# Stream mixing with three of its sixteen terms moved from TensorE to VectorE

## The chip, the cores and the metric

The kernel runs on one core of a Trainium2 chip. The metric is the device time of one execution in microseconds (us). TensorE (PE in the rows) multiplies matrices into PSUM banks, VectorE (DVE) and GpSimd (POOL) work elementwise, ScalarE (ACT) applies functions and scales, SyncE (SP) issues transfers. The engines run their own instruction streams and meet through semaphores.

## The reference, cut to what matters

The program is a block of four layers on 2048 rows of 512 numbers. The second layer normalises the rows, makes a 4x4 mixing matrix for each row from them, and mixes the row's four streams of 128 numbers. Only this mixing is touched by the change:

```python
x = x + jnp.tanh(g_ffn[0]) * _L0_ffn_ref(_layernorm(x, axis=-1), ...)
...
x_streams = x.reshape(B, T, n, C)                       # n = 4 streams of C = 128
x_pre = jnp.einsum('btnc,btn->btc', x_streams, H_pre)
y = x_pre @ W_branch
x_mixed = jnp.einsum('btij,btjc->btic', H_res, x_streams)
y_distributed = jnp.einsum('btc,btn->btnc', y, H_post)
return (x_mixed + y_distributed).reshape(B, T, nC)
```

Inside this function `x` is the normalised row. Each output stream i is a sum of four input streams j, each with its own weight for each row: sixteen terms in all.

## The kernel before, in words

The rows lie in SBUF as `x_all`, 16 tiles (t = 0 to 15) of 128 rows, one row to a partition. The stage of the change walks over the 16 tiles, with two buffers of everything (i = t mod 2). It begins and ends at a barrier of all engines. When it begins, `zz` holds the sixteen mixing weights of every row (already times tanh of the gate), and `pp` the four weights for `x_pre` and the four for `y`.

For each tile:

- VectorE's `norm` (L1280) subtracts the mean and scales by `rstd`; the result is the normalised tile `y2[:, i]` (called y in the rows), 128x512. It raises `y_rdy` (the semaphore is named c1_y).
- A per-row weight is applied by a matrix product with a diagonal matrix. GpSimd multiplies the identity by weights (L1241): `pre`, four diagonals in one instruction of 128x512, and `mixer`, the first eight diagonals (SHARE = 8) in one instruction of 128x1024. ScalarE makes the mixer's other eight with one instruction each (L1267).
- TensorE multiplies y by `pre` (4 products, L1221), then makes the 16 products of the mixing into one bank (L1229), four accumulated for each output stream, then one product with the branch matrix (L1233) on `xpT`, which ScalarE copies out of PSUM (L1271). The rows count two passes of a matmul for each product.
- VectorE's `update` waits for the mixing (`mix_done`), adds the bank to `x_all` (L1285), adds the branch with four weights (L1289, one 128x128 instruction a stream), then takes the new row statistics (L761, L763, L764). Then comes `norm` of tile t + 2.

The buffers order the work: GpSimd and ScalarE make the diagonals of tile t once the mixing of tile t - 2 is done; TensorE starts tile t when y and `pre` of tile t are there; y of tile t + 2 comes after the update of tile t. Each engine does its own instructions in the order of the program. On VectorE, `own.mark` counts an instruction when it is complete and `own.wait` waits for the last one counted; `own.link` does both.

Of the kernel before, what the change touches and what calls it, by code (L numbers as in the profile page):

```python
# [55 lines left out]
def flamingo_program(nc, x, ctx_kv, wq, wk, wv, wo, bo, rms_gain, gates, w24, base24, sig_gate, w_branch,  # L56
                     gate_w, bias, wgu, wd, consts, out):
    f32, f32r, i32 = mybir.dt.float32, mybir.dt.float32r, mybir.dt.int32
    ALU, ACT, AX = mybir.AluOpType, mybir.ActivationFunctionType, mybir.AxisListType.X

    ROWS, N = x.shape
    P = 128
# [9 lines left out]
    S = 4  # L72
# [13 lines left out]
    with ctx:  # L86
# [1115 lines left out]
        with ExitStack() as R:  # L1202
# [4 lines left out]
            names = ("c1_y", "pre_ready", "mixer_pool", "mixer_act", "xp_done", "xpT_ready", "mix_done", "yb_done", "mixed")  # L1207
            y_rdy, pre_ready, mixer_pool, mixer_act, xp_done, xpT_ready, mix_done, yb_done, mixed = (sem(n) for n in names)
            SHARE = 8

            with nc.Block() as block:  # L1211
                @block.tensor
                def _(pe):
                    def pair(u):
                        for i in range(2):
                            t = 2 * u + i
                            at_least(pe, y_rdy, t + 1)
                            at_least(pe, pre_ready, t + 1)
                            for j in range(S):

                                last = nc.tensor.matmul(psum[i][:, 0:P], y2[:, i, j * P:(j + 1) * P], pre[:, i, j, :],  # L1221
                                                        start=(j == 0), stop=(j == S - 1))
                            last.then_inc(xp_done, 1)
                            at_least(pe, mixer_pool, t + 1)
                            at_least(pe, mixer_act, t + 1)
                            at_least(pe, mixed, t - 1)
                            for k in range(S):
                                for j in range(S):
                                    last = nc.tensor.matmul(psum[4 + i][:, k * P:(k + 1) * P], mixer[:, i, S * k + j, :],  # L1229
                                                            y2[:, i, j * P:(j + 1) * P], start=(j == 0), stop=(j == S - 1))  # L1230
                            last.then_inc(mix_done, 1)
                            at_least(pe, xpT_ready, t + 1)
                            nc.tensor.matmul(psum[2 + i][:, 0:P], xpT[:, i, :], wb_sb[:, :],  # L1233
                                             start=True, stop=True).then_inc(yb_done, 1)

                    turns(nc.tensor, T // 2, pair)

                @block.gpsimd
                def _(pool):
                    def diagonals(out_, weights, count):  # L1240
                        return nc.gpsimd.tensor_tensor(  # L1241
                            out_, ident.unsqueeze(1).broadcast_to([P, count, P]),
                            weights.unsqueeze(2).broadcast_to([P, count, P]), ALU.mult)

                    def pair(u):
                        for i in range(2):
                            t = 2 * u + i
                            at_least(pool, mix_done, t - 1)
                            nc.gpsimd.sem_inc(passed)
                            if isinstance(t, int):  # L1250
                                first, rest = pp[:, t, 0, :], zz[:, t, 0:SHARE]
                            else:
                                first = pp[:, bass.ds(t, 1), 0, :].rearrange("p a k -> p (a k)")
                                rest = zz[:, bass.ds(t, 1), 0:SHARE].rearrange("p a k -> p (a k)")
                            diagonals(pre[:, i, :, :], first, S).then_inc(pre_ready, 1)
                            diagonals(mixer[:, i, 0:SHARE, :], rest, SHARE).then_inc(mixer_pool, 1)

                    turns(nc.gpsimd, T // 2, pair)

                @block.scalar  # L1260
                def _(act):
                    def pair(u):
                        for i in range(2):
                            t = 2 * u + i
                            at_least(act, mix_done, t - 1)
                            for k in range(SHARE, S * S):
                                last = nc.scalar.activation(mixer[:, i, k, :], ident, ACT.Copy,  # L1267
                                                            scale=at(zz, t, slice(k, k + 1)))
                            last.then_inc(mixer_act, 1)
                            at_least(act, xp_done, t + 1)  # L1270
                            nc.scalar.activation(xpT[:, i, :], psum[i][:, 0:P], ACT.Copy).then_inc(xpT_ready, 1)  # L1271

                    turns(nc.scalar, T // 2, pair)

                @block.vector
                def _(dve):
                    V = nc.vector

                    def norm(t, i):
                        V.tensor_scalar(y2[:, i, :], at(x_all, t), at(mv, t, slice(0, 1)), at(rstd, t),  # L1280
                                        ALU.subtract, ALU.mult).then_inc(y_rdy, 1)

                    def update(t, i):
                        dve.wait_ge(mix_done, t + 1)
                        own.link(V.tensor_tensor(at(x_all, t), at(x_all, t), psum[4 + i][:, :], ALU.add))  # L1285
                        dve.wait_ge(yb_done, t + 1)
                        for k in range(S):
                            stream = at(x_all, t, slice(k * P, (k + 1) * P))
                            last = V.scalar_tensor_tensor(out=stream, in0=psum[2 + i][:, 0:P],  # L1289
                                                          scalar=at(pp, t, 1, slice(k, k + 1)), in1=stream,  # L1290
                                                          op0=ALU.mult, op1=ALU.add)
                            if k < S - 1:
                                own.mark(last)
                            else:
                                last.then_inc(mixed, 1)
                        own.wait()
                        dve.wait_ge(mixed, t + 1)
                        row_stats(own, t, i)

                    norm(0, 0)  # L1300
                    norm(1, 1)
                    with V.Fori(0, T // 2 - 1) as u:
                        own.loop(u, 2 * (1 + S - 1 + 3))
                        for i in range(2):
                            update(2 * u + i, i)
                            norm(2 * u + 2 + i, i)
                        own.done(T // 2 - 1)
                    update(T - 2, 0)
                    update(T - 1, 1)
                    own.wait()  # L1310
                    ln_rstd(own)
# [975 lines left out]
```

## Time and profile before

| | before |
|---|---|
| time of three runs, us | 1522.35 median (1519.39 to 1527.14) |
| profiled execution, its own time, us | 1520.37 |
| its span in the trace, us | 1518.4 |
| stage of the change in the trace | about 774.7 to 856 us |
| instructions | 29972 |

The span is what the trace covers from the first instruction to the last; the execution's own time is 2.0 us longer. Instruction rows of the trace give start and duration; what stands in square brackets is idle time of that engine before the row and what ended it. A row with "x8" merges neighbours of one kind, and its time goes from the start of the first to the end of the last. PEld is the weight load of TensorE, which overlaps its matmuls. PEclk is the granted TensorE clock as a share of full speed (2.4 GHz at 1.00, 1.2 GHz at 0.50).

### The profile page before, as it was taken

The page shows a single profiled execution, that of the slowest core. Times are in us where ns is not written, and L with a number is a line of the kernel's source. Part 1 is how long each engine was busy: PE and PEld are TensorE (multiplying, and loading weights), DVE is VectorE, ACT ScalarE, POOL GpSimd, SP SyncE. Part 2 cuts the span into 40 slices and gives each one's busy share as a digit, 9 for nine tenths or more (in the row PEclk, how much of TensorE's full clock was granted, in tenths as well). Part 3 has the DMA queues.
Part 4 walks back from the last instruction along what each step waited for, and adds up shares of the span by engine and source line. Part 5 has one row for each costly group of instructions (what it writes and reads, how often), then busy time and mean ns, then how long its engine had stood idle before and what let it go on. Part 6 is the DMA issues. An engine that isn't in the chain of part 4 may idle for free. (4 is left out here: it accounts for less than half of the span.)

```text
span 1518.4 us, 29972 instructions
## 1 busy us (share of the span) xinstructions
PE 1193.6 (79%) x8231; PEld 932.5 (61%) x8231; DVE 1017.2 (67%) x2648; ACT 765.9 (50%) x1833; POOL 733.9 (48%) x735
## 2 busy tenths in 40 slices
PE   4689999999999977600059665687999999989997
PEld 3466666666666666600059623455887888877885
DVE  7988888888788748699977687885433333333338
ACT  4678778777788732277745342111333333333331
POOL 3688788887888830000046362001355554544540
PEclk8999999999999986555579896557999999999998
DMA  7355445554455421240000003205669798999977
GB/s 248 119 169 161 131 152 165 167 161 143 140 161 167 149 79 62 81 155 0 0 1 0 0 1 123 74 2 205 167 115 266 165 230 262 276 263 273 274 161 277
DMA packets 92026, 218.06 MB, mean 144 GB/s; under 512 B 15200, under 2 KB 15456, under 8 KB 87328
## 3 DMA queue, kind: packets, MB, share of 16 engines
q1 hardware_dynamic: 73440, 172.17, 33.1%
q0 software_dynamic: 18496, 44.78, 15.0%
q8 instruction: 46, 0.75, 0.2%
q14 instruction: 44, 0.36, 0.1%
HBM read 125.29 MB, written 91.62 MB: 143 GB/s over the span
## 5 line engine op out<-in xcount | busy, mean ns | idle before, releaser
L1686 POOL DMA_INDIRECT xg<-normed,token_of x79 | 77.6, 982 | 236.1 <-DVE slot_weight L2149 114.7
L2130 DVE TENSOR_TENSOR xt_lo<-bank,xt_hi 128x512 fp32r<-128x512 f32 x89 | 61.6, 692 | 176.1 <-ACT xt_hi L1937 176.1
L1693 POOL DMA_INDIRECT routed<-out_sb,comb x79 | 125.4, 1588 | 74.6 <-DMA routed<-out_sb,comb 54.4
L595 POOL TENSOR_TENSOR folded<-eq 128x256 f32<-128x256 f32 x128 | 118.1, 923 | 87.6 <-ACT eq L554 87.2
L1803 PE MATMUL bank<-ring_hi,xt_hi 128*128 (+1 forms) x356 | 149.3, 419 | 10.4 <-SPq L1623 8.5
L1803 PE MATMUL bank<-ring_hi,xt_lo 128*128 (+1 forms) x356 | 141.9, 398 | 0.0
L1803 PE MATMUL bank<-ring_lo,xt_hi 128*128 (+1 forms) x356 | 140.7, 395 | 0.0
L1919 ACT ACTIVATE silu<-bank 128x256 f32<-128x256 f32 x95 | 36.6, 385 | 197.3 <-PE bank L1803 197.3
L601 POOL TENSOR_TENSOR pq_sb<-eq,rq 128x512 f32<-128x512 f32 x128 | 135.2, 1057 | 0.0
L687 DVE TENSOR_REDUCE nmax<-bank 128x1 f32<-128x512 f32 x128 | 88.1, 688 | 64.3 <-PE bank L445 61.9
L1221 PE MATMUL bank<-pre,y 128*128 128x128 f32 x128 | 17.9, 285 | 142.3 <-DVE y L1280 142.3
L616 POOL TENSOR_TENSOR piece_lo<-piece,piece_hi 128x512 fp32r<-128x512 f32 x96 | 122.9, 1280 | 7.7
L543 ACT ACTIVATE ek<-bank,nmax 128x512 f32<-128x512 f32 x128 | 88.1, 688 | 66.0 <-DVE nmax L687 64.8
L1932 ACT ACTIVATE out_sb<-bank,slot_weight 128x512 f32<-128x512 f32 x79 | 54.4, 688 | 115.1 <-DMA routed<-out_sb,comb 62.1
L2118 DVE TENSOR_TENSOR zs<-silu,bank 128x256 f32<-128x256 f32 x95 | 39.9, 420 | 107.5 <-ACT silu L1919 106.9
L457 PE MATMUL bank<-cst,pq_sb 128*128 128x128 f32 x512 | 83.4, 286 | 27.6 <-issue 26.3
L1221 PEld LDWEIGHTS bank<-pre,y 128*128 128x128 f32 x128 | 16.4, 200 | 142.5 <-DVE y L1280 142.5
L1241 POOL TENSOR_TENSOR pre<-cst,pp 128x512 f32<-128x512 f32 x16 | 16.8, 1050 | 163.5 <-SPq L1211 138.4
L536 ACT ACTIVATE ekT<-bank 128x512 f32<-128x512 f32 x128 | 75.8, 592 | 36.6 <-PE bank L436 36.1
L701 DVE TENSOR_TENSOR qs<-bank,mx 128x512 f32<-128x512 f32 x128 | 88.5, 692 | 5.5
L554 ACT ACTIVATE eq<-qs 128x512 f32<-128x512 f32 x128 | 80.7, 631 | 22.6 <-DVE qs L701 17.1
L436 PE MATMUL bank<-cst,ek 128*128 128x128 f32 x512 | 78.6, 276 | 13.9 <-ACT pT L549 12.9
(346 smaller groups left out, 3511.8 us busy)
## 6 DMA issues: line engine op xcount, KB each, us to landing
ring_hi<-w_hi SPq DMA_DIRECT2D x18, 1536.0 KB, 7.7
ring_lo<-w_lo SPq DMA_DIRECT2D x18, 1536.0 KB, 12.9
w_hi<-piece_hi SPq DMA_DIRECT2D x96, 256.0 KB, 2.1
w_lo<-piece_lo SPq DMA_DIRECT2D x96, 256.0 KB, 2.4
piece<-in_wgu SPq DMA_DIRECT2D x64, 256.0 KB, 3.6
routed<-zeros SPq DMA_DIRECT2D x34, 256.0 KB, 3.1
piece<-in_wd SPq DMA_DIRECT2D x32, 256.0 KB, 3.0
comb<-routed SPq DMA_DIRECT2D x32, 256.0 KB, 4.7
```

What stands on the lines that cost most here:

```text
L436: last = nc.tensor.transpose(tr[:, i * P:(i + 1) * P], ek[:, (s - 1) % 2, i * P:(i + 1) * P], ident)
L457: last = nc.tensor.transpose(tr[:, h * P:(h + 1) * P], pq_sb[:, (s - 3) % 4, h * P:(h + 1) * P], ident)
L543: nc.scalar.activation(ek[:, s % 2, :], pk[:, :], ACT.Exp, bias=nmax[:, s:s + 1], accum_out=sk[:, parity, s:s + 1]).then_inc(ek_ready, 1)
L554: nc.scalar.activation(eq[:, s % 4, :], qs[:, s % 2, :], ACT.Exp).then_inc(eq_ready, 1)
L595: nc.gpsimd.tensor_tensor(folded[:, (s - 1) % 2, :, :], e[:, :, 0:D // 2], e[:, :, D // 2:D], ALU.add).then_inc(half_summed, 1)
L601: nc.gpsimd.tensor_tensor(pq_sb[:, k, :].rearrange("p (h d) -> p h d", d=D), eq[:, k, :].rearrange("p (h d) -> p h d", d=D), rq[:, k, :].u ...
L616: nc.gpsimd.tensor_tensor(piece_lo[:, place, :], piece[:, place, :], piece_hi[:, place, :].bitcast(f32), ALU.subtract).then_inc(piece_spli ...
L687: nc.vector.tensor_reduce(nmax[:, s:s + 1], pk[:, :], AX, ALU.max, negate=True).then_inc(kmax_ready, 1)
L701: nc.vector.tensor_tensor(qs[:, s % 2, :].rearrange("p (h d) -> p h d", d=D), logits, mx[:, s % 2, :].unsqueeze(2).broadcast_to([P, HEADS, ...
L1686: G.indirect_dma_start(xg[:, j % 4, :], None, normed, bass.IndirectOffsetOnAxis(index, 0)).then_inc(xg_loaded[j % 4], 16)
L1693: G.indirect_dma_start(routed[a % 2], bass.IndirectOffsetOnAxis(row_to[:, a:a + 1], 0), out_sb[:, a % 3, :], None, compute_op=ALU.add).the ...
L1803: last = nc.tensor.matmul(gu_bank[n % 2][:, :].rearrange("p (r m i) -> p r m i", r=1, m=2), v[:, c, :], w[:, :, :, c, :], start=(c == 0 an ...
```

## The change

Three of the sixteen terms, numbers 11, 14 and 15 (output stream 2 from input stream 3, output stream 3 from 2 and from 3), are no longer products. VectorE adds y times the weight straight onto `x_all`, one instruction of 128x128 each, ahead of its wait for the mixing. Each of these reads two tensors in SBUF, y and `x_all`, and the weight column of `zz`. TensorE makes 13 products, and ScalarE five diagonals instead of eight. GpSimd's work is as it was.

```diff
+            ON_VECTOR = (2 * S + 3, 3 * S + 2, 3 * S + 3)
...
                             for k in range(S):
-                                for j in range(S):
+                                terms = [j for j in range(S) if S * k + j not in ON_VECTOR]
+                                for j in terms:
                                     last = nc.tensor.matmul(psum[4 + i][:, k * P:(k + 1) * P], mixer[:, i, S * k + j, :],
-                                                            y2[:, i, j * P:(j + 1) * P], start=(j == 0), stop=(j == S - 1))
+                                                            y2[:, i, j * P:(j + 1) * P], start=(j == terms[0]), stop=(j == terms[-1]))
...
                             for k in range(SHARE, S * S):
-                                last = nc.scalar.activation(mixer[:, i, k, :], ident, ACT.Copy,
-                                                            scale=at(zz, t, slice(k, k + 1)))
+                                if k not in ON_VECTOR:
+                                    last = nc.scalar.activation(mixer[:, i, k, :], ident, ACT.Copy,
+                                                                scale=at(zz, t, slice(k, k + 1)))
...
                     def update(t, i):
+                        at_least(dve, y_rdy, t + 1)
+                        for k in ON_VECTOR:
+                            stream = at(x_all, t, slice(k // S * P, (k // S + 1) * P))
+                            own.mark(V.scalar_tensor_tensor(out=stream, in0=y2[:, i, k % S * P:(k % S + 1) * P],
+                                                            scalar=at(zz, t, slice(k, k + 1)), in1=stream,
+                                                            op0=ALU.mult, op1=ALU.add))
+                            if k != ON_VECTOR[0]:
+                                own.wait()
                         dve.wait_ge(mix_done, t + 1)
```

On VectorE, in the loop over the tiles, the row order from the end of one `update` to the branch terms of the next was this (ISA and REGISTER_ALU rows only set up addresses and waits; line numbers are those of the kernel before):

```order
L764 TENSOR_SCALAR mv<-moments 128x2
L1280 ISA x2
L1280 TENSOR_SCALAR y<-x_all,mv,rstd 128x512
L1285 ISA [waits mix_done]
L1285 TENSOR_TENSOR x_all<-x_all,bank 128x512
L42 REGISTER_ALU
L1289 ISA [waits yb_done,dve_own]
```

In the changed kernel the same place reads as follows (its line numbers are some higher: L1283 is `norm`, L1290 the new terms, L1296 the addition of the bank, L1300 the branch terms):

```order
L1283 TENSOR_SCALAR y<-x_all,mv,rstd 128x512
L1290 ISA [waits c1_y]
L1290 ISA
L1290 SCALAR_TENSOR_TENSOR x_all<-y,zz,x_all 128x128
L1290 ISA
L1290 SCALAR_TENSOR_TENSOR x_all<-y,zz,x_all 128x128
L42 REGISTER_ALU
L1290 ISA [waits dve_own]
L1290 SCALAR_TENSOR_TENSOR x_all<-y,zz,x_all 128x128
L42 REGISTER_ALU
L1296 ISA [waits mix_done,dve_own]
L1296 TENSOR_TENSOR x_all<-x_all,bank 128x512
```

Between `norm` and the addition of the bank stand now three instructions; the third and the addition each wait for VectorE's own last one.

On TensorE one tile was four, sixteen and one product, and is now four, thirteen and one; a row with a wait stands apart from the ones behind it:

```order
-L1221 MATMUL bank<-pre,y 128x128 [waits pre_ready,c1_y]
-L1221 MATMUL bank<-pre,y 128x128 x3
-L1229 MATMUL bank<-y,mixer 128x128 [waits mixer_act,mixer_pool]
-L1229 MATMUL bank<-y,mixer 128x128 x15
-L1233 MATMUL bank<-wb_sb,xpT 128x128 [waits xpT_ready]
```

```order
+L1222 MATMUL bank<-pre,y 128x128 [waits pre_ready,c1_y]
+L1222 MATMUL bank<-pre,y 128x128 x3
+L1231 MATMUL bank<-y,mixer 128x128 [waits mixer_act,mixer_pool]
+L1231 MATMUL bank<-y,mixer 128x128 x12
+L1235 MATMUL bank<-wb_sb,xpT 128x128 [waits xpT_ready]
```

Nothing else moved on TensorE: the waits stand where they stood.

## Rows read from the trace of the kernel before

**Rows 1.** Windows, 10 us; span, then busy PE, PEld, DVE, ACT, POOL, PEclk

```profile
804.00:814.00 10.00, 10.00 (x92) 10.00 (x91) 7.15 (x21) 5.96 (x22) 6.09 (x5) 1.00 0.00 0
```

**Rows 2.** Timeline of one steady tile, all engines; start, us, engine, line

```profile
787.14 1.06 PE L1221 MATMUL bank<-pre,y 128*128 128x128 f32 x8
787.24 0.69 DVE L1285 TENSOR_TENSOR x_all<-x_all,bank 128x512 f32 x1 [0.53 <-PE bank L1229]
787.36 1.04 POOL L1241 TENSOR_TENSOR pre<-cst,pp 128x512 f32<-128x512 f32 x1 [1.79 <-PE bank L1229]
...
788.04 3.74 PE L1229 MATMUL bank<-y,mixer 128*128 128x128 f32 x32
788.09 1.13 DVE L1289 SCALAR_TENSOR_TENSOR x_all<-bank,pp,x_all 128x128 f32 x4 [0.17 <-DVE x_all L1285]
...
788.36 1.90 POOL L1241 TENSOR_TENSOR mixer<-cst,zz 128x1024 f32<-128x1024 f32 x1
...
790.82 0.55 DVE L1280 TENSOR_SCALAR y<-x_all,mv,rstd 128x512 f32 x1
...
791.93 0.69 DVE L1285 TENSOR_TENSOR x_all<-x_all,bank 128x512 f32 x1 [0.56 <-PE bank L1229]
```

**Rows 3.** Waits view, from the stage to the first work behind it

```profile
POOL pre L1241 <- SPq L1211: 138.4, 1, 138.4
...
DVE x_all L1285 <- PE bank L1229: 13.7, 16, 4.3
...
PE bank L1343 <- ACT y2c L1370: 7.1, 1, 7.1
```

**Rows 4.** Lines view, all of the trace: VectorE's scalar_tensor_tensor, mean ns last but one

```profile
L1289 DVE SCALAR_TENSOR_TENSOR x_all<-bank,pp,x_all 128x128 f32 x56 | 15.8, 345 | 2.4 <-DVE x_all L1285 2.4
...
L201 DVE SCALAR_TENSOR_TENSOR ln_tmp<-ln_tmp,ss 128x128 f32<-128x128 f32 x3 | 0.9, 292 | 0.1
```

**Rows 5.** Timeline, start of the stage: VectorE's first two norms beside GpSimd

```profile
774.80 1.38 DVE L1280 TENSOR_SCALAR y<-x_all,mv,rstd 128x512 f32<-128x512 f32 x1 [0.52 <-PEq L1034]
...
776.10 2.11 DVE L1280 TENSOR_SCALAR y<-x_all,mv,rstd 128x512 f32<-128x512 f32 x1
...
774.86 1.04 POOL L1241 TENSOR_TENSOR pre<-cst,pp 128x512 f32<-128x512 f32 x1 [138.44 <-SPq L1211]
775.86 2.08 POOL L1241 TENSOR_TENSOR mixer<-cst,zz 128x1024 f32<-128x1024 f32 x1
```

**Rows 6.** Timelines of VectorE and of GpSimd, rows at 57 us

```profile
57.20 0.17 DVE L200 TENSOR_TENSOR ln_tmp<-rstd 128x14 f32<-128x14 f32 x1
57.41 1.12 DVE L201 SCALAR_TENSOR_TENSOR ln_tmp<-ln_tmp 128x14 f32<-128x14 f32 x1
...
57.22 1.28 POOL L616 TENSOR_TENSOR piece_lo<-piece,piece_hi 128x512 fp32r<-128x512 f32 x1
```

**Rows 7.** Timeline, first tile's update and the first norm in the loop

```profile
782.55 0.69 DVE L1285 TENSOR_TENSOR x_all<-x_all,bank 128x512 f32 x1 [4.34 <-PE bank L1229]
...
786.16 0.55 DVE L1280 TENSOR_SCALAR y<-x_all,mv,rstd 128x512 f32 x1
```

**Rows 8.** Timeline, end of the stage: last norm, last two updates

```profile
847.09 0.55 DVE L1280 TENSOR_SCALAR y<-x_all,mv,rstd 128x512 f32 x1
...
848.09 0.69 DVE L1285 TENSOR_TENSOR x_all<-x_all,bank 128x512 f32<-128x512 f32 x1 [0.46 <-PE bank L1229]
...
851.12 0.17 DVE L764 TENSOR_SCALAR mv<-moments 128x2 f32<-128x2 f32 x1
...
852.78 0.69 DVE L1285 TENSOR_TENSOR x_all<-x_all,bank 128x512 f32<-128x512 f32 x1 [1.49 <-PE bank L1229]
```

**Rows 9.** Windows of 3 us in other stages; PE busy first, PEclk third from the end

```profile
608.00:611.00 3.00, 1.25 (x11) 1.06 (x11) 2.96 (x8) 0.00 (x0) 0.00 (x0) 1.00 0.00 0
611.00:614.00 3.00, 2.60 (x18) 2.48 (x17) 2.17 (x6) 1.20 (x3) 0.00 (x0) 0.66 0.00 0
...
880.00:883.00 3.00, 1.64 (x8) 0.61 (x6) 2.80 (x7) 1.05 (x3) 1.64 (x4) 1.00 0.01 3
```

More of the change, by code:

```diff
@@ L1302, in _ @@
                     with V.Fori(0, T // 2 - 1) as u:
-                        own.loop(u, 2 * (1 + S - 1 + 3))
+                        own.loop(u, 2 * (len(ON_VECTOR) + 1 + S - 1 + 3))
                         for i in range(2):
```

## Prediction

> **What bounds the kernel now.** I read the windows of the stage first. In ten microseconds TensorE is busy for all ten at full granted clock, 1.00, and VectorE for 7.15 and GpSimd for 6.09 [rows 1]: TensorE looks like the bound. The timeline of one tile shows how near the others are [rows 2]. A turn goes from one addition of the bank to the next, 787.24 to 791.93, 4.69 us; the first norm in the loop starts at 786.16 and the last at 847.09, thirteen turns of 4.69 [rows 7, 8]. In it TensorE makes 42 passes (21 products), 0.112 each. VectorE goes from the addition at 787.24 to the start of `norm` at 790.82, 3.58, and to its end 0.55 later, 4.13; then it waits for the bank. So it has only 0.56 to spare in a turn [rows 2]; the waits view gives 13.7 us over all 16, of which 4.3 is the first tile alone [rows 3]. The stage lies between barriers: GpSimd waits 138.4 us for its beginning, and TensorE's first work behind it is 7.1 us late behind VectorE's end of the stage [rows 3]. Nothing else runs under it, so what the stage gains or loses the kernel does.
>
> **TensorE and ScalarE, the parts removed.** Three products are six passes, 6 x 0.112 = 0.67 a tile. TensorE's own turn would be 4.02. ScalarE loses three of eight diagonals; it was not waited for, so this is nothing.
>
> **VectorE, the part added.** The trace has no 128x128 instruction of this kind on y. The nearest rows [rows 4]: 292 ns with SBUF inputs, 345 with a PSUM one. Four of the latter take 1.13, so they follow at (1.13 - 0.345) / 3 = 0.26 [rows 2]. An own wait leaves a gap of 0.17 [rows 2]. The changed order has two such waits. I take 0.26 for the first term, 0.29 and 0.17 for the second and its wait, 0.29 and 0.17 for the third, less 0.1 for the overlap with `norm` in front: 1.1 us. The ends are 0.9 (neighbours overlap more) and 1.3 (0.345 each, no overlap). The wait for y costs nothing: that tile's `norm` was one turn ago.
>
> VectorE alone is then at 4.13 + 1.1 = 5.2 a turn, against 4.69: the saving of 0.67 lies on an engine that stops being the bound, and 1.1 is put on one with 0.56 to spare.
>
> The Trainium skill ("VectorE: DVE Perf Modes", The TRN2 errata) gives 58 + elements cycles at 0.96 GHz for an SBUF operation, an estimate of 0.19 us for 128; this trace has 0.29, so I don't use it. By it the three terms would cost some 0.8, and VectorE would still be over 4.69.
>
> **VectorE against GpSimd.** The start of the stage shows something that costs more. `norm` takes 0.55 in the steady turns, but the second one at 776.10 took 2.11: it ended at 778.21, 0.27 after GpSimd's `mixer` (775.86 + 2.08 = 777.94). The first took 1.38 and ended 0.28 after `pre` (775.90), and `mixer`, 1.90 elsewhere, took 2.08 [rows 2, 5]. So `norm` waits, within its row's time, for the GpSimd one under way, and goes ahead of GpSimd's next. The kind of instruction that the change adds does so too: a scalar_tensor_tensor of 128x14 with two SBUF inputs started at 57.41 and ended at 58.53, and GpSimd's L616 ran from 57.22 to 58.50 [rows 6]. The addition of the bank and the branch terms (one input from PSUM) ran beside GpSimd at their usual 0.69 and 1.13 [rows 2]. Now `norm` begins at 790.82, after GpSimd has finished at 790.26: the two miss each other. They won't once VectorE sets the pace.
>
> The Trainium skill ("SBUF — State Buffer", Who interferes with whom) has the same as a rule: a VectorE instruction with two SBUF inputs, or in a two-port mode, and a GpSimd instruction that reads SBUF exclude each other, the later one fully blocked. By that rule the new terms are open to it every tile; the rows above agree.
>
> I follow the turns with zero at the end of `norm` of tile t+1. TensorE starts that tile within 0.1. Before, 0.90 to the mixing and 3.89 from there to the addition; less 0.67 this is 4.1, so the bank is ready at 4.2 and GpSimd starts 0.12 later: `pre` from 4.3 to 5.3, `mixer` to 7.2 [rows 2].
> - Free turn: new terms until 1.1, `norm` reached at 1.1 + 3.58 = 4.7. That is inside `pre`; it ends at 5.3 + 0.28 = 5.6. `mixer` is pushed to 7.4, which is 1.8 into the next turn.
> - Blocked turn: the first new term waits for `mixer` until 1.8, ends at 1.95, the other two and their waits take it to 2.8. `norm` is reached at 2.8 + 3.58 = 6.4, inside the next `mixer` (5.3 to 7.2); it ends at 7.5. GpSimd is idle after that until 4.3: the next turn is free.
>
> So 5.6 and 7.5 should alternate, 6.55 on average. Both lengths hang on GpSimd's ends; a block of new terms of 0.9 or 1.3 would change neither.
>
> **The sum.** First, tile 0's bank comes 0.67 earlier and its new terms hide in the 4.34 that VectorE waits there [rows 7]: -0.7. Then thirteen turns, the first of uncertain kind: six or seven blocked, 84.2 or 86.1, taken as 85, against 847.64 - 786.71 = 60.9 [rows 7, 8]: +24.1. Last, from the end of the last `norm` to the last addition was 5.14, set by TensorE; now VectorE sets it: terms 1.1, the update before (848.09 to 851.29) 3.2, terms 1.1, a gap 0.1, 5.5 [rows 8]: +0.4. Together +23.8. The profiled execution's own 1520.4 becomes 1544.2; the median of the three runs lies 2 us above the profiled one, and 1522.35 + 23.8 would be 1546.2; between the two I say 1545. The rivals' times below are from the median.
>
> **The rivals.**
> - *VectorE alone, no collisions:* 5.2 a turn, 13 x 0.54 - 0.7 + 0.4 = +6.7, 1529; with the new terms at 0.9 or 1.3, +4 or +9. A gentler kin: the turns settle on 5.6 throughout, 13 x 0.91 - 0.3 = +11.6, 1534. For it: collisions depend on phase, and my phases have margins of only 0.4 at `pre`'s start. Against: GpSimd is busy 2.9 of every turn and VectorE exposed in 1.6.
> - *Worse lockstep:* every turn blocked at 7.5, 13 x 2.8 = +36, 1559. It needs GpSimd to begin each tile about 1 us later than I have it.
> - *Clock:* TensorE would be idle 2.5 of 6.5 us. In other stages a stretch with 1.25 of 3 us busy was followed by one granted 0.66, while one with 1.64 of 3 stayed at 1.00 [rows 9]. At 0.50 a tile would take twice 4.02, 8.0, and held there throughout the stage costs 13 x 3.35 = +44, 1566. In single tiles it is mostly hidden: the bank would be ready at 8.2, and is asked for at 5.6 + 2.8 = 8.4 or 7.5 + 1.1 = 8.6. The Trainium skill ("TensorE: Matmul & The Clock Gate", HAM oscillation) has it that gaps between bursts bring the clock down each time; by it this rival would be the rule, which the row at 880 speaks against.
> - *Faster:* VectorE's body, 4.13, with no gap, is 0.56 below the present turn. If the three terms added less than 0.5, the turn would shrink; with nothing at all for them it is 13 x -0.5 - 0.7 = -7, 1515. The point from which it decides is 0.5 us for three instructions and two waits; the waits alone are 0.34. Three of the cheapest row at 0.17 [rows 6] would already be over.
>
> **How the numbers follow.** Alternating turns, 1538 to 1551: 0.62. VectorE alone or its gentler kin, 1526 to 1536: 0.20. Worse lockstep or the low clock, 1553 to 1568: 0.14. Faster: 0.03; the change doing nothing: 0.01. The time is the likeliest's. The range, 1529 to 1558, leaves out the lower half of the second case and most of the third. A measurement of this kernel tells about 0.5% from no change, 7.6 us: slower by more than that begins at 1530. That is all of the first and third cases and half of the second, 0.86; the other half is "same", 0.11; faster 0.03.
>
> **What the profile after would show.** TensorE's 13 products in 26 passes and idle time before its first product of each tile, ended by VectorE's `norm`. VectorE with no wait for the bank after tile 0. `norm` well over its 0.55, with ends 0.3 after a GpSimd end. One new term in every second turn of over 1.5 us, ending with `mixer`. Norm ends 5.6 and 7.5 apart by turns, the stage some 24 us longer and nothing changed outside. I am wrong if the new terms keep to 0.3 beside a running GpSimd instruction, if `norm` stays at 0.55, or if TensorE is still never idle.

## The result: 1.2% slower, a stage of 84 us became one of 109

| | before | after |
|---|---|---|
| time, us, median (range) | 1523.30 (1519.39 to 1527.14), 4 runs | 1541.62 (1539.99 to 1544.53), 4 runs |
| ratio, 95% interval | | 1.0122 (1.009 to 1.0155) |
| profiled execution's own time | 1520.37 | 1544.53 |
| stage, from its first norm to the next stage's first VectorE row | 84.2 | 109.3 |

The stage is 25.0 us longer in the profiled executions, and the rest of the span is 0.9 shorter. The profiled execution of the changed kernel is the slowest of its four: the profiled ones are 24.2 apart, the medians 18.3. The forecast was +23.8 for the profiled execution, and 1545 for the time, 22.7 over the median that it knew. Below, "stage" is always measured as in the last row of the table, and a "turn" from one end of norm to the next, or from one addition of the bank to the next where norm isn't on VectorE (there the stage begins with the making of `shift`, below).

The rows that show the matter are VectorE's, grouped by line (busy us, mean ns of one). Of the changed kernel:

```profile
L1290 DVE SCALAR_TENSOR_TENSOR x_all<-y,zz,x_all 128x128 f32 x42 | 24.3, 604 | 2.2 <-DVE x_all L1290 2.1
L1283 DVE TENSOR_SCALAR y<-x_all,mv,rstd 128x512 f32 x14 | 12.5, 892 | 1.0
L764 DVE TENSOR_SCALAR mv<-moments 128x2 f32 x14 | 6.1, 434 | 2.0
```

A norm in the loop took 0.55 before [rows 2]; now 0.89 on average. The new terms take 0.60 on average with a median of 0.35. Even the copy of two numbers a row, L764, took 0.43 where it had 0.17. The timeline has who is met. VectorE and GpSimd, from two windows of the changed kernel's trace:

```profile
803.74 0.47 DVE L764 TENSOR_SCALAR mv<-moments 128x2 f32 x1
804.12 2.20 DVE L1283 TENSOR_SCALAR y<-x_all,mv,rstd 128x512 f32 x1
804.14 1.90 POOL L1243 TENSOR_TENSOR mixer<-cst,zz 128x1024 f32<-128x1024 f32 x1
...
816.33 1.34 DVE L1283 TENSOR_SCALAR y<-x_all,mv,rstd 128x512 f32 x1
816.34 1.04 POOL L1243 TENSOR_TENSOR pre<-cst,pp 128x512 f32<-128x512 f32 x1 [0.96 <-PE bank L1231]
817.34 2.08 POOL L1243 TENSOR_TENSOR mixer<-cst,zz 128x1024 f32<-128x1024 f32 x1
817.58 2.24 DVE L1290 SCALAR_TENSOR_TENSOR x_all<-y,zz,x_all 128x128 f32 x2
...
823.05 1.90 POOL L1243 TENSOR_TENSOR mixer<-cst,zz 128x1024 f32<-128x1024 f32 x1
...
823.76 1.21 DVE L764 TENSOR_SCALAR mv<-moments 128x2 f32 x1
824.88 0.53 DVE L1283 TENSOR_SCALAR y<-x_all,mv,rstd 128x512 f32 x1
```

Each long VectorE row ends close behind the end of a GpSimd row: norm at 806.32 (`mixer` at 806.04), norm at 817.67 (`pre` at 817.38), the two terms at 819.82 (`mixer` at 819.42), the copy at 824.97 (`mixer` at 824.95). The turn that ends with the norm at 816.33 is the forecast's free turn (6.06 long, where it had 5.6): norm goes between `pre` and `mixer`, `mixer` is pushed to 2.08, and the next terms wait for it.

TensorE has become the one that waits. In sixty microseconds of the stage it is busy for 42.5, VectorE for 51.3, at a granted clock of 0.91 (windows: span, PE, PEld, DVE, ACT, POOL, PEclk):

```profile
790.00:850.00 60.00, 42.53 (x324) 41.39 (x324) 51.29 (x113) 16.16 (x54) 27.92 (x20) 0.91 0.00 0
```

### The profile page after: what moved, and what is told of

Same layout as the page of the kernel before. It is cut to its first block and busy times, and to the rows that moved or that the text cites. A ratio compares the mean times of both kernels' runs of the same rounds, so it can differ in the third digit from the quotient of the medians.

```text
span 1542.5 us, 29838 instructions
## 1 busy us (share of the span) xinstructions
PE 1194.4 (77%) x8135; PEld 930.3 (60%) x8135; DVE 1049.3 (68%) x2696; ACT 751.6 (49%) x1785; POOL 736.0 (48%) x735
## 5 line engine op out<-in xcount | busy, mean ns | idle before, releaser
L1814 PE MATMUL bank<-ring_hi,xt_hi 128*128 (+1 forms) x356 | 149.7, 421 | 10.7 <-SPq L1634 9.6
L1222 PE MATMUL bank<-pre,y 128*128 128x128 f32 x128 | 21.6, 321 | 165.5 <-DVE y L1283 165.2
L554 ACT ACTIVATE eq<-qs 128x512 f32<-128x512 f32 x128 | 80.7, 631 | 22.8 <-DVE qs L701 17.1
```

The source lines that it names most:

```text
L554: nc.scalar.activation(eq[:, s % 4, :], qs[:, s % 2, :], ACT.Exp).then_inc(eq_ready, 1)
L1814: last = nc.tensor.matmul(gu_bank[n % 2][:, :].rearrange("p (r m i) -> p r m i", r=1, m=2), v[:, c, :], w[:, :, :, c, :], start=(c == 0 an ...
```

## The experiments

One table first. "Turn" is the mean of the steady ones; a pair a/b means that they alternate.

| kernel | stage, us | against before | turns | ratio (95%) |
|---|---|---|---|---|
| before | 84.2 | | 4.69 | |
| changed | 109.3 | +25.0 | 5.27 to 7.80, mean 6.56 | 1.0122 (1.009 to 1.0155) |
| changed, again | 108.7 | +24.4 | 5.27 to 7.77, mean 6.53 | 1.0136 (1.0112 to 1.016) |
| GpSimd away | 92.4 | +8.1 | 5.28/5.46 | 1.0037 (1.0019 to 1.0056) |
| terms added only | 112.6 | +28.4 | 5.27/8.43 | 1.0172 (1.0133 to 1.0211) |
| products removed only | 77.0 | -7.2 | 4.05/4.42 | 0.9937 (0.9914 to 0.9961) |
| TensorE kept busy, 7 products | 97.4 | +13.2 | 5.58 | 1.0121 (1.0083 to 1.016) |
| the same, again | 97.4 | +13.2 | 5.58 | 1.0122 (1.0097 to 1.0148) |
| TensorE kept busy, 4 products | 107.6 | +23.4 | 5.27 to 8.65, mean 6.51 | 1.0159 (1.0126 to 1.0193) |
| GpSimd paced | 92.4 | +8.1 | 5.27/5.46 | 1.0062 (1.0041 to 1.0083) |
| GpSimd in smaller pieces | 107.0 | +22.8 | 6.10 to 6.43 | 1.0152 (1.0117 to 1.0187) |
| norm on ScalarE, terms between | 86.7 | +2.5 | 4.22/5.81 | 0.9997 (0.9978 to 1.0016) |
| the same, GpSimd paced | 76.7 | -7.6 | 4.23/4.26 | 0.9924 (0.9901 to 0.9948) |
| the same, two terms | 77.5 | -6.7 | 4.22/4.27 | 0.9939 (0.9918 to 0.996) |

The two kernels that were profiled twice had nearly the same stage again (109.3 and 108.7, 97.4 and 97.4), and more scatters outside it: in the profiles of all these kernels the stage begins between 769.5 and 775.0 us, and the span goes on for 657.1 to 665.6 us behind it, though none of them is changed there. So the stage column is good to about 0.6, as far as two repeats can tell, and the ratio is what the whole kernel keeps, to 0.2 to 0.4%.

Two theories were on trial. One: VectorE's norm, copy and new terms wait for GpSimd's instructions. Two: the cost is VectorE's added work, and TensorE at the lower clock for the rest.

**GpSimd away.** After the first two tiles GpSimd writes single numbers instead of the diagonals, so the products that follow use old weights.

```diff
-                            diagonals(pre[:, i, :, :], first, S).then_inc(pre_ready, 1)
-                            diagonals(mixer[:, i, 0:SHARE, :], rest, SHARE).then_inc(mixer_pool, 1)
+                            if isinstance(t, int):
+                                diagonals(pre[:, i, :, :], first, S).then_inc(pre_ready, 1)
+                                diagonals(mixer[:, i, 0:SHARE, :], rest, SHARE).then_inc(mixer_pool, 1)
+                            else:
+                                nc.gpsimd.memset(pre[:, i, 0, 0:1], 0.0).then_inc(pre_ready, 1)
+                                nc.gpsimd.memset(mixer[:, i, 0, 0:1], 0.0).then_inc(mixer_pool, 1)
```

> The changed kernel, but GpSimd makes its diagonals for the first two tiles only; for the others it writes one number into each buffer and raises the same semaphores, so the mixing of 14 tiles uses old diagonals and the output is not the reference's. TensorE, ScalarE and VectorE do what they do in the changed kernel. Theory one (VectorE's instructions wait for GpSimd's that are under way): norm, the copy of the statistics (L764 in the kernel before) and the new terms all keep to their usual 0.55, 0.17 and 0.35, and a turn is 5.2 to 5.3 us instead of 6.56 on average, the stage some 17 us shorter than in the changed kernel and about 7 longer than before. Theory two (VectorE's added work, and the rest from TensorE at the lower clock): turns stay near 6.5 wherever the clock falls, the stage within 4 us of the changed kernel's.

```profile
L1294 DVE SCALAR_TENSOR_TENSOR x_all<-y,zz,x_all 128x128 f32 x42 | 15.9, 406 | 2.7 <-DVE x_all L1294 2.1
L1287 DVE TENSOR_SCALAR y<-x_all,mv,rstd 128x512 f32 x14 | 7.7, 546 | 1.6
...
L764 DVE TENSOR_SCALAR mv<-moments 128x2 f32 x14 | 2.4, 169 | 2.0
```

These are the lines of the same three groups; the mean of the terms, 406, still holds 1.12 and 1.98 us in the first tile, and the median is 0.35. Against the changed kernel the terms lose 8.4 us, norm 4.8 and the copy 3.7, together 16.9, and the stage is 109.3 - 92.4 = 16.9 shorter: the whole difference stands in these three groups. Theory one was right to 0.2 a turn. What is left, +8.1, is VectorE's own work. But taking GpSimd's work away also takes away its reading and writing, and the clock came up to 1.00 as well, so this alone doesn't separate the two.

**Terms added only.** Sixteen products and eight ScalarE diagonals as before, and the terms as well.

```diff
-                                terms = [j for j in range(S) if S * k + j not in ON_VECTOR]
+                                terms = list(range(S))
...
-                                if k not in ON_VECTOR:
-                                    last = nc.scalar.activation(...)
+                                last = nc.scalar.activation(...)
```

> The new terms are put on VectorE and nothing is taken away: TensorE makes all 16 products and ScalarE all eight diagonals, so three terms are added twice and the output is not the reference's. Theory one: the bank is ready 0.67 us later in each turn, and GpSimd starts as much later, so the phases shift, but the collisions stay: turns between 5.3 and 7.8, 5.6 to 6.6 on average, the stage 12 to 25 us longer than before. Theory two: VectorE alone at 5.25, TensorE at 4.69 with little idle time and so at full clock: the stage about 8 us longer than before.

```profile
790.00:800.00 10.00, 7.68 (x67) 7.29 (x65) 8.56 (x19) 4.29 (x15) 4.96 (x4) 1.00 0.00 0
...
830.00:840.00 10.00, 9.68 (x84) 9.48 (x84) 8.47 (x18) 5.33 (x18) 3.02 (x2) 1.00 0.00 0
```

The clock is 1.00 in every stretch from 790 on, and the stage is the longest of all: +28.4, more than the 12 to 25 expected. With the clock steady the turns alternate strictly, 5.27 and 8.43. The two kinds in its VectorE and GpSimd rows:

```profile
807.23 0.55 DVE L1282 TENSOR_SCALAR y<-x_all,mv,rstd 128x512 f32 x1
807.87 2.86 DVE L1289 SCALAR_TENSOR_TENSOR x_all<-y,zz,x_all 128x128 f32 x2
...
814.64 1.11 DVE L764 TENSOR_SCALAR mv<-moments 128x2 f32 x1
...
807.55 1.12 POOL L1243 TENSOR_TENSOR pre<-cst,pp 128x512 f32<-128x512 f32 x1 [5.52 <-PE bank L1231]
808.64 1.94 POOL L1243 TENSOR_TENSOR mixer<-cst,zz 128x1024 f32<-128x1024 f32 x1
...
813.84 1.90 POOL L1243 TENSOR_TENSOR mixer<-cst,zz 128x1024 f32<-128x1024 f32 x1
```

After a free norm the two terms meet both GpSimd instructions (2.86), and in the same turn the copy meets the next `mixer` (1.11). So theory two falls: the low clock isn't needed for the loss. It also shows that the removal, set beside the added terms, is worth only 112.6 - 109.3 = 3.3 us of stage.

**Products removed only.** No new terms on VectorE (the second edit is only the count of its own marks).

```diff
-                        for k in ON_VECTOR:
+                        for k in ():
...
-                        own.loop(u, 2 * (len(ON_VECTOR) + 1 + S - 1 + 3))
+                        own.loop(u, 2 * (1 + S - 1 + 3))
```

> Thirteen products and five ScalarE diagonals, and no terms on VectorE: three of sixteen terms are left out and the output is not the reference's. It shows what the removal can bring at most. Both theories: VectorE's body of 4.13 and a gap of 0.1 set the turn, 4.2 to 4.3 instead of 4.69, not TensorE's 4.02; the stage 6 to 7 us shorter than before. Under theory one norm may be seen waiting if GpSimd's start slips under it, then less is gained (turns up to 4.6).

The turn is 4.24 on average, VectorE's body and a gap: an addition that waits 0.30 for the bank and one that follows norm at once, by turns. Norm, 0.55, waits for nobody. The stage is 7.2 shorter, where 6 to 7 was expected: three products are 0.67 a tile on TensorE, and 0.45 a turn comes of it.

**TensorE kept busy.** Products into a bank that nobody reads, seven in one kernel and four in the next.

```diff
                                              start=True, stop=True).then_inc(yb_done, 1)
+                            for _ in range(FILL):
+                                nc.tensor.matmul(psum[6 + i][:, 0:P], ident, wb_sb[:, :], start=True, stop=True)
```

> The changed kernel with seven products more a tile on TensorE behind the branch product, into a bank that nobody reads; they are there only to keep it busy (5.6 us a tile at full clock). Theory one: the granted clock stays at 1.00 in the stage, and the turns still are 6.5 on average, now in the alternation of 5.6 and 7.5 that was forecast, since no bank comes late: the stage within 3 us of the changed kernel's. Theory two: with the clock up the turns fall to 5.6 or less, the stage 10 us or more shorter.

Theory one's number was a miss and theory two's fitted: every turn 5.58, the stage 11.8 us shorter than the changed kernel's, by putting more work on TensorE. The rows say why. At 5.58 a tile TensorE is the bound again, VectorE waits for the bank, and the addition and GpSimd's start come together:

```profile
811.31 0.55 DVE L1286 TENSOR_SCALAR y<-x_all,mv,rstd 128x512 f32 x1
...
813.33 0.69 DVE L1299 TENSOR_TENSOR x_all<-x_all,bank 128x512 f32 x1 [0.27 <-PE bank L1232]
...
816.62 0.17 DVE L764 TENSOR_SCALAR mv<-moments 128x2 f32 x1
...
813.37 1.04 POOL L1246 TENSOR_TENSOR pre<-cst,pp 128x512 f32<-128x512 f32 x1 [2.67 <-PE bank L1232]
814.37 1.90 POOL L1246 TENSOR_TENSOR mixer<-cst,zz 128x1024 f32<-128x1024 f32 x1
```

GpSimd is done at 816.27 and the copy comes at 816.62. Either the pace or the clock could have done this; four products tell them apart.

> The changed kernel with four idle products more a tile on TensorE instead of seven: 22 products, 4.9 us a tile, less than VectorE's own 5.27, so TensorE is nearly always busy but doesn't set the pace. It tells apart what the seven did, which made 5.58 a turn without a collision. Collisions with phase: the clock stays at 1.00, VectorE sets the pace, drifts behind GpSimd and is blocked again: turns of 5.3 and more beside some of 6 to 8, 6 us or more on average, and longer than with seven. Clock: at 1.00 the turns are 5.27 to 5.3 throughout, the stage 4 us shorter than with seven.

```profile
790.00:850.00 60.00, 49.57 (x406) 48.62 (x405) 51.20 (x109) 16.67 (x57) 26.72 (x19) 0.94 0.00 0
```

With 4.9 us of work TensorE doesn't set the pace: the turns are 5.27 to 8.65, 6.51 on average, and the stage is 10 us longer than with seven. The clock wasn't held at 1.00 as both had expected, but 0.94 against 0.91 in the changed kernel; a clean test of the clock this isn't, and what tells is the kernel above with 1.00 and turns of 8.43. But the turns of this kernel, taken one by one, speak too: those of 7.55 to 8.65 all stand at a granted 1.00, so it isn't the lower clock that makes them long. Since the kernel with seven had the changed kernel's ratio in spite of its shorter stage, both were run once more, side by side:

> The changed kernel itself, once more. Its first profiled execution was the slowest of four, with a stage 25.0 us longer than before, while the ratio of 1.0122 stands for 18.6 us. If the phases fall differently from execution to execution (the lower clock of TensorE comes in other tiles), this profile has another sequence of turns, a stage 14 to 28 us longer than before, and the same collisions in it; if the pattern is fixed, the turns are the same to 0.1 us, and the difference lies outside the stage. The ratio should be 1.012 to 1.016.

The pattern is fixed. The turns come in the same order and to 0.2 us of the first time (7.75, 5.28, 7.62, 5.27, 6.06, 7.77, 7.55, 5.29, 6.05, 7.76, 5.28, 5.83, 7.46), and the stage is 108.7. The first profile was no extreme, against what I had half expected. (The kernel before was profiled once.)

> The changed kernel with seven idle products a tile on TensorE, once more, beside the changed kernel on the same chip. Its stage was 11.8 us shorter than the changed kernel's in the profiles, but its ratio the same, 1.0121. If the profiles are typical, the ratio is 0.4 to 0.8 points below the changed kernel's, with turns of 5.58; if the changed kernel's first profile was an extreme, the two stay within 0.3 points.

The stage is 97.4 again, and the ratio 1.0122 again, 0.14 points below the changed kernel's where the stages differ by 0.7%. Its profiled execution took 1529.63, the shortest of its six (up to 1544.23). The five that weren't profiled took 1536.52 to 1544.23, and those of the changed kernel beside them 1539.00 to 1545.59. So the whole kernel keeps little of what the stage gains, in executions that weren't profiled. Whether their stage is longer than in the profile or something behind it is, no run shows: it stays open.

**GpSimd paced.** The last new term raises a semaphore that GpSimd waits for as well (and VectorE, in place of its own count).

```diff
                             at_least(pool, mix_done, t - 1)
+                            at_least(pool, added, t - 1)
...
+                            else:
+                                last.then_inc(added, 1)
+                        dve.wait_ge(added, t + 1)
```

> The changed kernel, all its work kept; GpSimd's diagonals of tile t wait not only for the mixing of tile t-2 but also for VectorE's last new term of that tile, so that GpSimd always starts beside the addition of the bank and ends (2.9 us) before the copy of the statistics and norm (3.2 and 3.56 behind it). Collisions: none are left, all turns 5.3 as with GpSimd away, the stage 15 to 17 us shorter than the changed kernel's and 8 longer than before, though a wait was added. If the cost were TensorE's clock or VectorE's own work: turns as in the changed kernel, 6.5, or longer by the wait.

This is the changed kernel's work to the last instruction, with one wait more. GpSimd's rows and VectorE's in one turn:

```profile
808.81 1.04 POOL L1244 TENSOR_TENSOR pre<-cst,pp 128x512 f32<-128x512 f32 x1 [2.40 <-DVE x_all L1292]
809.81 1.90 POOL L1244 TENSOR_TENSOR mixer<-cst,zz 128x1024 f32<-128x1024 f32 x1
...
808.69 0.69 DVE L1303 TENSOR_TENSOR x_all<-x_all,bank 128x512 f32 x1
...
811.97 0.17 DVE L764 TENSOR_SCALAR mv<-moments 128x2 f32 x1
812.25 0.55 DVE L1285 TENSOR_SCALAR y<-x_all,mv,rstd 128x512 f32 x1
812.88 0.61 DVE L1292 SCALAR_TENSOR_TENSOR x_all<-y,zz,x_all 128x128 f32 x2
```

GpSimd runs from 808.81 to 811.71, beside the instructions that don't mind it, and every other row has its free length. The stage is 92.4, to the tenth that of GpSimd away: 16.9 us for the time at which two engines meet. The whole kernel keeps half to two thirds of it: the ratio went from 1.0122 and 1.0136 to 1.0062, intervals apart, 9 to 11 us. The clock was 1.00 from 790 to 850 here as well, so this kernel by itself leaves the clock as a rival; the one with the terms added only takes it away, with 1.00 and turns of 8.43. With the clock at 1.00 in both, the turns are long where GpSimd runs beside the copy, norm and the terms, and 5.37 where the same GpSimd instructions run elsewhere. The two together settle theory one.

**GpSimd in smaller pieces.** Six instructions of 128x256 instead of 128x512 and 128x1024.

```diff
-                            diagonals(pre[:, i, :, :], first, S).then_inc(pre_ready, 1)
-                            diagonals(mixer[:, i, 0:SHARE, :], rest, SHARE).then_inc(mixer_pool, 1)
+                            for a in range(0, S, 2):
+                                last = diagonals(pre[:, i, a:a + 2, :], first[:, a:a + 2], 2)
+                            last.then_inc(pre_ready, 1)
+                            for a in range(0, SHARE, 2):
+                                last = diagonals(mixer[:, i, a:a + 2, :], rest[:, a:a + 2], 2)
+                            last.then_inc(mixer_pool, 1)
```

> The changed kernel with GpSimd's 12 diagonals in six instructions of two diagonals (128x256, 0.7 to 0.9 us each by the like rows in other stages) instead of two of 1.04 and 1.90. GpSimd works longer, 4.5 us a tile. Collisions: VectorE waits for one piece at a time, at most 0.8 where it was 1.9, but meets more of them, up to one at the copy, one at norm and one or two at the terms: turns of 5.6 to 6.6, 6.1 on average, the stage 0 to 10 us shorter than the changed kernel's. Clock or own work: unchanged at 6.5.

```profile
799.39 0.86 DVE L1287 TENSOR_SCALAR y<-x_all,mv,rstd 128x512 f32 x1
800.18 1.32 DVE L1294 SCALAR_TENSOR_TENSOR x_all<-y,zz,x_all 128x128 f32 x2
801.65 0.47 DVE L1294 SCALAR_TENSOR_TENSOR x_all<-y,zz,x_all 128x128 f32 x1 [0.15 <-DVE x_all L1294]
```

Each wait is shorter, and nearly every instruction has one: 0.86 for norm's 0.55, 1.32 for 0.61, 0.47 for 0.35. The stage is 2.2 us shorter than the changed kernel's, at the low end of what was expected, and the kernel's ratio isn't better.

**A version meant to be faster.** VectorE needs room and GpSimd a place. Norm goes to ScalarE, from a table `shift` of mean times minus rstd made once, and the terms of tile t+1 follow the statistics of tile t.

```diff
+                            nc.scalar.activation(y2[:, i, :], at(x_all, t), ACT.Identity, bias=at(shift, t),
+                                                 scale=at(rstd, t)).then_inc(y_rdy, 1)
...
+                        summed = own.mark(V.bn_stats(stats[:, i, :], at(x_all, t)))
+                        if ahead:
+                            at_least(dve, y_rdy, t + 2)
+                            first = term(t + 1, 1 - i, ON_VECTOR[1])
+                        own.wait(summed)
...
+                        gathered = own.mark(V.bn_aggr(moments[:, i, :], stats[:, i, :]))
+                        if ahead:
+                            term(t + 1, 1 - i, ON_VECTOR[0])
+                        own.wait(gathered)
+                        own.mark(V.tensor_scalar(at(mv, t), moments[:, i, :], 1.0, None, ALU.mult))
+                        if ahead:
+                            own.wait(first)
+                            term(t + 1, 1 - i, ON_VECTOR[2], True)
```

> A version meant to be faster. Norm goes to ScalarE (one instruction of 0.80 as in the next stage; VectorE makes its offsets once), and the three new terms of tile t+1 are put into the gaps behind the statistics of tile t. VectorE's turn is then 0.86 + 1.27 + 0.69, aggregate and copy with their terms, some 4.2; TensorE's is 4.02, ScalarE's 2.7 and GpSimd's 2.9. Turns of 4.1 to 4.4, with GpSimd done before the terms but for one, which may wait 0.3: the stage 5 to 9 us shorter than before. If collisions return, or ScalarE comes too late, turns of 4.7 and more.

```profile
808.71 0.69 DVE L1317 BATCH_NORM_STATS2 stats<-x_all 128x6 f32 x1
...
808.99 1.90 POOL L1245 TENSOR_TENSOR mixer<-cst,zz 128x1024 f32<-128x1024 f32 x1
809.32 1.71 DVE L1291 SCALAR_TENSOR_TENSOR x_all<-y,zz,x_all 128x128 f32 x1
```

Half a miss: the free turns are 4.22 as worked out, but they alternate with 5.81, in which the first term meets `mixer`. It takes 1.71 in the turn shown and 1.86 to 1.94 in the later ones, where it has 0.35 free; it was expected to wait 0.3. The kernel is where it was before the change.

The same with GpSimd paced as above, and six of its mixer diagonals instead of eight, so that it ends ahead of the first term:

```diff
-            SHARE = 8
+            SHARE = 6
...
                             at_least(pool, mix_done, t - 1)
+                            at_least(pool, added, t - 1)
```

> The version with norm on ScalarE and the terms in the gaps, which fell to turns of 4.23 and 5.81 because the first term met GpSimd's mixer. Two edits: GpSimd also waits for VectorE's last term of the tile before last, as in the paced kernel, so it starts beside the addition of the bank; and it makes six mixer diagonals instead of eight (ScalarE seven instead of five), so it is done 2.5 us after that, ahead of the first term at 2.7. Collisions: all turns 4.2 to 4.3 as the free ones there, the stage 6 to 7 us shorter than before, the kernel 0.4% faster. If the long turns there had another cause, such as ScalarE coming late, they stay: 5.0 on average.

```profile
802.18 1.04 POOL L1245 TENSOR_TENSOR pre<-cst,pp 128x512 f32<-128x512 f32 x1 [1.81 <-DVE x_all L1292]
802.22 0.69 DVE L1304 TENSOR_TENSOR x_all<-x_all,bank 128x512 f32 x1 [0.30 <-DVE x_all L1292]
...
803.18 1.47 POOL L1245 TENSOR_TENSOR mixer<-cst,zz 128x768 f32<-128x768 f32 x1
804.34 0.69 DVE L1318 BATCH_NORM_STATS2 stats<-x_all 128x6 f32 x1
...
804.95 0.34 DVE L1292 SCALAR_TENSOR_TENSOR x_all<-y,zz,x_all 128x128 f32 x1
```

GpSimd ends at 804.65 and the first term starts at 804.95. The turns are 4.22 to 4.30, in the end 4.23 and 4.26 by turns, the stage is 7.6 us shorter than before, and the kernel 0.76% faster (0.5% to 1.0%) than before, by the two ratios 2% faster than the changed one. The stage gains about what leaving the products out altogether gave (7.2), not all of the 0.67 a tile, 10.7 over 16 tiles, that TensorE is spared. Norm on ScalarE with all sixteen products wasn't run. With two terms:

> The same with two terms on VectorE (11 and 15) and 14 products. TensorE needs 38 passes, 4.24 a tile, VectorE some 3.9, so TensorE is the bound again and has no gaps: turns of 4.24 to 4.3, the stage 6 to 7 us shorter than before, within 1.5 us of the version with three terms. With collisions: turns over 4.5 beside norm-free ones.

It is the same within what can be told, so the third term brings nothing that shows: the stage 77.5, the ratio 0.9939 (0.9918 to 0.996).

## Why the prediction was right, by its steps

**TensorE isn't the bound, VectorE is.** Right. VectorE's turn without collisions was put at 5.2 and is 5.28 and 5.46 by turns, 5.37 (GpSimd away, GpSimd paced). A new term takes 0.35 like the row with a PSUM input, not 0.29, so the block is 1.16 from norm's end where I had 1.1; and in every second turn (the body of the loop holds two tiles) the first term starts 0.08 after norm's end where it otherwise starts 0.09 before it. Left of the 25 us: +8.1 for VectorE's own work, where the rival with no collisions had +6.7; this was a little low.

**Collisions with GpSimd.** Right, and 16.9 us of the 25.0. The term of the sum was thirteen turns in 85 us, +24.1; measured from the end of the loop's first norm (785.50) to the last's (870.73) they took 85.2, against 60.9, +24.3.

**The pattern.** Only in part. I had 5.6 and 7.5 alternating; the turns were 7.75, 5.27, 7.80, 5.28, 6.07, 7.74, 7.56, 5.28, 6.06, 7.75, 5.28, 5.93, 7.46. The mean is 6.56 against my 6.55, and that is partly luck, since two steps were missing. First, the copy of the statistics is a tensor_scalar like norm, and I had read its 0.17 as safe; it is hit where norm would have been a moment later (1.21 at 823.76), which then leaves norm and the terms free. Second, the clock. I priced a tile at the lower clock as hidden, and for the wait for the bank it nearly is (one addition in the loop waits 0.61, where the others have a gap of 0.14); but it makes GpSimd start later, and that changes who is met. Two turns of the changed kernel, one after the other, as windows (columns as above) from norm's end to norm's end:

```profile
825.41:832.96 7.55, 4.29 (x36) 4.09 (x36) 6.67 (x14) 1.73 (x6) 2.89 (x2) 1.00 0.00 0
832.96:838.24 5.28, 5.22 (x32) 5.22 (x33) 4.28 (x14) 1.85 (x6) 0.00 (x0) 0.68 0.00 0
```

And three rows of the second:

```profile
834.01 4.69 PE L1231 MATMUL bank<-y,mixer 128*128 128x128 f32 x26
...
837.70 0.55 DVE L1283 TENSOR_SCALAR y<-x_all,mv,rstd 128x512 f32 x1
...
838.98 1.19 POOL L1243 TENSOR_TENSOR pre<-cst,pp 128x512 f32<-128x512 f32 x1 [6.30 <-PE bank L1231]
```

The mixing took 4.69 for its 26 passes, where it took 3.07 in the turns before, and so GpSimd began at 838.98, after norm had ended at 838.25. All four free turns of 5.27 or 5.28 in the changed kernel are of this kind, at a granted clock of 0.50 to 0.69 and with no GpSimd instruction in them, while its six turns of 7.46 to 7.80 stand at 0.94 to 1.00. The lower clock came with the short turns, not with the long ones. At a steady 1.00 (terms added only) the alternation is strict, as I had it, with 8.43 for the long turn because the terms can meet both GpSimd instructions, and a mean of 6.83. That the tiles at the lower clock soften the loss as a whole is what these two kernels suggest; no run holds the changed kernel at full clock without moving its phases, so it isn't shown. Of the signs that I named, a new term of over 1.5 us came in four of the thirteen turns and not in every second, and norm was well over its 0.55 in four; the copy of the statistics took part of what they didn't.

**The first tile, -0.7.** Wrong. The first addition comes 7.81 us behind the stage's first norm, and 7.75 before. TensorE starts the stage at half clock and gets to full speed later here (granted 0.79 from 779 to 780, 5.4 us into the stage; before, 0.90 from 779.0, 4.2 into it), so 26 passes took 4.31 where 32 had taken 4.29 before.

**The end, +0.4.** It is +0.7: from the last norm's end to the last addition 5.85, where the last tile at the lower clock makes VectorE wait 0.80 for the bank.

**The rivals.** "VectorE alone" is what the paced kernel shows, and not what the change did. "Faster" had its point at 0.5 us for three terms with their waits; they take 1.16, and only when norm was off VectorE was there room. Collisions that stay at every turn (7.5 throughout) didn't come, but not because a blocked turn always frees the next: in the changed kernel 7.75 was followed by 7.55, and with four idle products turns of 8.65, 7.55 and 7.56 came in a row at a granted 1.00. In both kernels the free turn behind them was one at 0.68. The clock held at 0.50 throughout (1566) didn't come either.

**What the stage gains or loses the kernel does.** Nearly so in the profiled execution of this change (+24.2 against +25.0 in the stage). But the medians moved by 18.3, and in other kernels they follow the stage still less: seven idle products give back 11.8 of the stage and nothing of the ratio, the pacing 16.9 of the stage and 9 to 11 of the kernel. So that the time came within 3.4 of my 1545 is no proof of this step, and why the medians keep less stays open.

The Trainium skill ("SBUF — State Buffer", Who interferes with whom) says that the shared pair is held for the whole instruction and that the loser is fully blocked. The runs agree: a row of 0.17 that took 1.21 and ended with `mixer`. The Trainium skill's formula for an SBUF operation ("VectorE: DVE Perf Modes", The TRN2 errata) gives an estimate of 0.19 us for 128 elements. It doesn't fit the 0.35 measured.

## What to carry to other kernels

When a trace shows two engines missing each other by a fraction of a microsecond, as GpSimd's end at 790.26 and norm at 790.82 did, ask which wait keeps it so, and whether the change takes that wait away; here the bound on TensorE did, and moving the bound to VectorE cost twice as much through collisions as through work. Before splitting or shrinking the instructions that collide, try a wait that places them: one semaphore gave back 16.9 of 25.0 us of the stage (half of the whole kernel's loss), smaller pieces 2.2. And a saving on the engine that is the bound is worth at most the distance to the next engine (0.45 of 0.67 a tile here, with nothing put on VectorE), so room must be made there first. Last, compare whole executions too and not the stage alone: seven idle products made the stage 11.8 shorter and the kernel no faster.

## What the runs showed of the hardware

- Which row starts first doesn't say who goes first: norm at 816.33 started 0.01 ahead of `pre` and waited for it (1.34), as norm at 774.80 did, 0.06 ahead [rows 5]. At the next end the one that waits goes ahead of the other engine's next: `mixer` took 2.08 there instead of 1.90.
- The size of the VectorE instruction doesn't matter for the wait: 128x2 took 1.21 us where it has 0.17.
- More work on TensorE made the stage shorter: seven useless products a tile, 11.8 us (the whole kernel's ratio stayed at 1.012).
- The granted clock didn't simply follow TensorE's busy time. From 790 to 850 TensorE was busy 43.4 of 60 us at 1.00 with the terms added only, 42.5 at 0.91 in the changed kernel, and 49.6 at 0.94 with four idle products a tile. In the changed kernel it sat idle for 3.46 us before 793.29 and the clock was at 0.50 when it went on; it sat idle for 3.47 before 825.47 and went on at 1.00. With the terms added only it sat idle for 3.47 in every second turn, and the clock stayed at 1.00.
